# First attention of a two-layer block: modulation by chunks, shared first score tile, paired output products with a ratio of sums

### What is the reference?

```python
mod = (_silu(L0_c) @ L0_wmod).reshape(L0_c.shape[0], 6, 1, -1)
sa, ca, ga = mod[:, 0], mod[:, 1], mod[:, 2]
ga = (2 * (ga >= 0) - 1) * jnp.maximum(jnp.abs(ga), 0.25)
h = _layernorm(x, axis=-1) * (1 + ca) + sa          # 512 rows of 512
q, k, v = h @ w_q, h @ w_k, h @ w_v                 # 32, 8, 8 heads of 128
lq = h @ w_lq                                       # 128 wide
lk, lv = lq @ w_lk, h @ w_lv                        # 32 heads of 128 each
q, k, lk = rope(q), rope(k), rope(lk)
attn = causal_attn(q, repeat(k, 4), repeat(v, 4), SCALE)
lat = causal_attn(q, lk, lv, SCALE)
x = x + ga * (attn @ w_o + lat @ w_lo)
```

### Which lines change?

- The condition vector is loaded once, and TensorE spreads it over the partitions (a product with a row of ones). The first two modulation matrices are loaded in four chunks each, between weight pieces, and the modulated norm is made chunk by chunk; ScalarE writes it to the wide PSUM banks. As each chunk comes, the projections `lq`, `vT`, `q` and `k` each take their part of it (`project_first`).
- The first group's values go to the wide banks, ahead of the first scores. The pipeline begins one step earlier; filler transposes (24, 14, and 6 of 18) are gone or fewer.
- Shared and latent keys lie side by side; the 128-column tiles of both units of a head are made in one product of 256 columns.
- The maximum is taken as a minimum of the negatively scaled scores, so the separate negation goes; an exponential waits for its own tile alone.
- A latent unit's probabilities are multiplied by (sum of the shared unit / sum of the latent unit) on ScalarE before they are transposed. Both units' output products of a head then add up in one bank, and one accumulation per head and tile scales them.
- The spreading of the gate goes from VectorE (four operations) to ScalarE (one).

```diff
-    LAG = 3
+    LAG = 4
-    FIRST_STEP = -2
-    STEPS = range(FIRST_STEP, U + LAG)
-    WS, QS = 4, 4
+    FIRST_STEP = -3
+    STEPS = range(FIRST_STEP, U + 3)
+    WS, QS, OS = 4, 3, 3
...
+            def project_first():
+                for c in range(NC):
+                    pe.wait_ge(norm.lo_done[c], 1)
+                    for item in first_items:
...
+                        last = mm3(pe, bank_of(item), left, hT[:, c, :], c == 0, c == NC - 1)
...
-                for i in SCORE_ORDER:
-                    bank, at = SCORE_BANK[i]
-                    mm3(pe, ps_s[:, bank, at:at + (i + 1) * P], (qh[:, i * P:(i + 1) * P], ql[:, i * P:(i + 1) * P]),
-                        (kh[:, 0:(i + 1) * P], kl[:, 0:(i + 1) * P]), True, True).then_inc(scored, 1)
+                for i in UNIT_ORDER:
+                    bank, at = UNIT_BANK[i]
+                    rows = (qh[:, i * P:(i + 1) * P], ql[:, i * P:(i + 1) * P])
+                    if i == 0 and not latent:
+                        both = ps_s[:, bank, at:at + K * P].rearrange("p (k n) -> p k n", k=K)
+                        mm3(pe, both, rows, (kh[:, :, 0:P], kl[:, :, 0:P]), True, True).then_inc(scored, 1)
...
+            def scale_latent(u):
+                if not exists(u) or u % K == 0:
+                    return
+                act.wait_ge(ratio_done, u // K + 1)
+                for i in range(TB):
+                    row = prob[:, u % 2, SCORE_AT[i]:SCORE_AT[i] + (i + 1) * P]
+                    act.activation(row, row, ACT.Copy, scale=ratio[:, u // K % 2, i:i + 1]).then_inc(scaled, 1)
...
             def exponentials(u, tiles):
                 if not exists(u):
                     return
-                act.wait_ge(neg_done, u + 1)
                 for i in tiles:
+                    act.wait_ge(masked, TB * u + (0, 2, 1, 3).index(i) + 1 if u % K else TB * u + UNIT_ORDER.index(i) + 1)
...
             def transposes(u, pc):
...
-                pe.wait_ge(exp_done, TB * (u + 1))
+                if u % K:
+                    pe.wait_ge(scaled, TB * (u // K + 1))
+                else:
+                    pe.wait_ge(exp_done, TB * (u + 1))
...
-            def out_product(u, t):
-                if not exists(u):
-                    return
-                item = ("wo", u, t)
-                pe.wait_ge(o_lo, u + 1)
-                pe.wait_ge(split_done, piece_n["wo", u, 0] + 1)
+            def out_product(h, t):
+
+                item = ("wo", h, t)
                 wait(pe, bank_free, use[item] - 2)
-                mm3(pe, bank_of(item), oT[:, u % 2, t * P:(t + 1) * P], wo[:, u % WS, :], True, True).then_inc(proj_done, 1)
-
+                for u in range(K * h, K * h + K):
+                    pe.wait_ge(o_lo, u + 1)
+                    pe.wait_ge(split_done, piece_n["wo", u, 0] + 1)
+                    last = mm3(pe, bank_of(item), oT[:, u % OS, t * P:(t + 1) * P], wo[:, u % WS, :], u % K == 0, u % K == K - 1)
+                last.then_inc(proj_done, 1)
...
-            keep_busy(pe, ps_t[:, 0], ident, 18)
-            project(("lq", 0, 0))
+            pe.wait_ge(silu_done, 1)
+            keep_busy(pe, ps_x[:, 0], ident, 12)
+            project_first()
```

More of the change, by code:

```diff
@@ L52 @@
 SCORE_ORDER = (2, 0, 3, 1)
+UNIT_BANK = [(2, 256), (2, 0), (1, 0), (0, 0)]
+UNIT_ORDER = (2, 1, 0, 3)
 SCORE_AT = [0, 128, 384, 768]
@@ L264, in items, with products @@
             found += [("lv", g, 2 * (step - 1) + t) for t in range(2)]
+        elif step is None:
+            found += [("lv", 0, t) for t in (range(TB) if s == -1 else ())]
+        if (s + 3) % K == 0 and (s + 3) // K < HEADS:
+            found.append(("q", (s + 3) // K, 0))
         if (s + 2) % K == 0 and (s + 2) // K < HEADS:
[L266 to L269, removed]
+            found.append(("lk", (s + 2) // K, 0))
+        if (s + 3) % UB == 0 and (s + 3) // UB < GROUPS:
             found.append(("k", (s + 3) // UB, 0))
         return found
+    def products(s):
+        h, second = divmod(s - LAG, K)
+        if not 0 <= h < HEADS:
+            return []
+        if h == HEADS - 1:
+            return [] if second else [(h, t) for t in range(TB)]
+        return [(h, 2 * second + t) for t in range(2)]
     order = [("lq", 0, 0)]
     for s in STEPS:
-        order += [("wo", s - LAG, t) for t in range(TB) if 0 <= s - LAG < U] + items(s)
+        order += [("wo", h, t) for h, t in products(s)] + items(s)
     use = {item: n + 1 for n, item in enumerate(order)}
@@ L423, in _, with first_mods @@
         def _(sp):
-            sp.dma_start(silu_c[:].rearrange("p l d -> p (l d)"), a["c"].partition_broadcast(P)).then_inc(c_in, 16)
-            sp.dma_start(ident[:], a["ident"]).then_inc(ident_in, 16)
+            def first_mods(m):
+                for n in range(AHEAD):
+                    layer, j = MODS[n]
+                    sp.dma_start(mod_weights(n)[:, m], a[f"L{layer}_wmod"][j * D + m * P:j * D + (m + 1) * P]).then_inc(
+                        first_mod_in[m][n], 16)
             for t in range(TB):
@@ L442, in load @@
                 sp.dma_start(slot, weight_source(piece)).then_inc(raw_in[n % RAW], 16)
-            mod_load(0)
-            mod_load(1)
-            for piece in first_pieces[:RAW]:
+            for m in range(NC):
+                first_mods(m)
+                for piece in first_pieces[2 * m:2 * m + 2] if m < 2 else ():
+                    load(piece)
+            for piece in first_pieces[4:RAW]:
                 load(piece)
-            for n, t in k.items():
-                sp.dma_start(t[:], a[n]).then_inc(const_in, 16)
+            for n in ("cos", "sin"):
+                sp.dma_start(k[n][:], a[n]).then_inc(const_in, 16)
             for piece in first_pieces[RAW:]:
                 load(piece)
+            sp.dma_start(k["mask"][:], a["mask"]).then_inc(mask_in, 16)
             for s, found in piece_steps.items():
@@ L573, in split_pieces @@
                     split_high(piece)
-            act.wait_ge(c_in, 16)
-            act.activation(silu_c[:], silu_c[:], ACT.Silu).then_inc(silu_done, 1)
+            act.dma_start(c_row, a["c"].unsqueeze(0)).then_inc(c_in, 16)
+            act.dma_start(ident[:], a["ident"]).then_inc(ident_in, 16)
+            act.wait_ge(c_spread, 1)
+            act.activation(silu_c[:], ps_x[:], ACT.Silu).then_inc(silu_done, 1)
             norm.rows_scalar(act)
[L578 to L581, removed]
+            between = [first_pieces[2:4], first_pieces[4:5], first_pieces[5:6], []]
+            split_high(first_pieces[0])
+            split_high(first_pieces[1])
+            for c in range(NC):
+                act.wait_ge(norm.turned, TB)
+                act.wait_ge(mod_step, AHEAD * (c + 1))
+                act.activation(norm.h[:, c], norm.ps(c), ACT.Identity, bias=norm.shift[:, c:c + 1],
+                               scale=norm.scale[:, c:c + 1]).then_inc(norm.h_done[c], 1)
+                act.wait_ge(norm.h_done[c], 1)
+                act.activation(hT.hi[:, c], norm.h[:, c], ACT.Copy).then_inc(norm.hi_done, 1)
+                for piece in between[c]:
+                    split_high(piece)
+            for piece in first_pieces[6:-2]:
                 split_high(piece)
             high(("lq", 0, 0))
+            for piece in first_pieces[-2:]:
+                split_high(piece)
             for s in STEPS:
                 turning = [item for item in items(s - 1) if is_rope(item)]
-                exponentials(s, SCORE_ORDER[:2])
+                for item in items(s):
+                    if item[0] == "gate":
+                        spread_gate(item)
+                exponentials(s, UNIT_ORDER[:2])
                 if s >= U:
@@ L589, in _ @@
                 pT_high(s - 1, 0)
+                first_plain = [item for item in items(s)[:2] if item[0] in ("v", "lv")] if s < 0 else []
+                for item in first_plain if s > FIRST_STEP else ():
+                    high(item)
                 for item in turning[:1]:
@@ L593, in _ @@
                     o_high(s - 2)
-                exponentials(s, SCORE_ORDER[2:])
+                exponentials(s, UNIT_ORDER[2:])
                 pT_high(s - 1, 1)
@@ L599, in _ @@
                     swap(items(s)[0])
+                first_v = [item for item in items(s)[:1] if item[0] == "v"]
+                for item in first_v if s > 0 else ():
+                    high(item)
+                scale_latent(s)
                 split_pieces(s)
-                for item in items(s):
+                for item in items(s)[len(first_v if s > 0 else first_plain):]:
                     if is_rope(item) and not alone:
@@ L659, in modulation @@
                     dve.wait_ge(mod_step, NC * (n + 1))
[L660 to L665, removed]
+                    wait(dve, gate_ready, GATE_ITEMS.index(n))
+                    then(dve.tensor_scalar(gate_sign[:], gate_raw[:], 0.0, 2.0, ALU.is_ge, ALU.mult))
```

(124 more changed lines are left out.)

212 lines of the change are left out of this document (117 added, 95 removed).

### Where does the old version spend its time?

The page is one execution under the profiler, slowest core; times in us unless marked ns, Lnnn a source line. Parts: engine busy times, 40 slices in busy tenths (PEclk is TensorE's granted clock), DMA queues, the critical chain, the costliest instruction groups (busy, mean ns, idle before and its releaser), DMA issues. The chain is left out here.

```text
span 1098.2 us, 17573 instructions; the slowest of 8 cores (1090.7 to 1098.2 us)
## 1 busy us (share of the span) xinstructions
PE 1036.7 (94%) x5454; PEld 874.5 (80%) x5454; DVE 783.2 (71%) x1805; ACT 667.2 (61%) x1538; POOL 653.2 (59%) x512
## 2 busy tenths in 40 slices
PE   3989999999989999999999999999989997999987
PEld 2778888888878888888887888888867775888866
DVE  6248877887887788788778768867877345556557
ACT  5557756674655676477566556756638327676565
POOL 3646854773665477368557546854627626876553
PEclk8999999999989999999999899999999999899999
DMA  8202322142132213212222211221014114645462
GB/s 257 62 29 58 87 78 73 53 110 73 50 90 65 69 55 109 76 58 82 73 78 57 59 39 49 67 59 58 1 39 150 58 58 135 179 144 156 129 228 77
DMA packets 76673, 94.22 MB, mean 86 GB/s; under 512 B 5699, under 2 KB 40387, under 8 KB 76582
## 3 DMA queue, kind: packets, MB, share of 16 engines
q1 hardware_dynamic: 76582, 93.10, 28.8%
HBM read 92.56 MB, written 0.26 MB: 85 GB/s over the span
## 5 line engine op out<-in xcount | busy, mean ns | idle before, releaser
L551 ACT ACTIVATE a_prob<-a_prob,a_neg 128x384 f32<-128x384 f32 (+3 forms) x256 | 141.3, 554 | 173.4 <-DVE a_neg L680 173.4
L481 POOL TENSOR_TENSOR a_rope<-a_rope,a_sin 128x512 f32<-128x512 f32 x72 | 93.0, 1292 | 216.8 <-ACT a_rope L532 216.8
L715 DVE SCALAR_TENSOR_TENSOR all_acc<-a_ps_x,a_inv,all_acc 128x512 f32<-128x512 f32 x236 | 176.3, 747 | 25.6 <-PE a_ps_x L64 7.6
L673 DVE CUSTOM_DVE_ANT_0 a_prob<-wide_ps_wide,a_mask 128x384 f32<-128x384 f32 (+3 forms) x256 | 112.6, 484 | 47.6 <-PE wide_ps_wide L64 47.4
L62 PE MATMUL a_ps_x<-a_wo_lo,a_oT_hi 128*128 128x512 f32 x256 | 113.2, 442 | 13.0 <-DVE a_rope L623 8.9
L697 DVE TENSOR_TENSOR a_pT_lo<-a_ps_t,a_pT_hi 128x384 fp32r<-128x384 f32 (+1 forms) x192 | 108.9, 595 | 11.2 <-ACT a_pT_hi L560 5.6
L484 POOL TENSOR_TENSOR a_rope<-a_rope 128x512 f32<-128x512 f32 x72 | 94.4, 1311 | 13.6 <-DVE a_rope L623 2.9
L63 PE MATMUL a_ps_x<-a_wo_hi,a_oT_lo 128*128 128x512 f32 x256 | 101.3, 396 | 0.0
L64 PE MATMUL a_ps_x<-a_wo_hi,a_oT_hi 128*128 128x512 f32 x256 | 101.1, 395 | 0.0
L469 POOL TENSOR_TENSOR a_wo_lo<-wide_ring,a_wo_hi 128x512 fp32r<-128x512 f32 x65 | 84.7, 1302 | 23.3 <-ACT a_wo_hi L524 23.3
L843 PE MATMUL a_ps_t<-all_ident,a_prob 128*128 128x128 f32 x640 | 91.1, 273 | 3.4 <-DVE a_pT_lo L697 3.4
(11 more groups left out here) (373 smaller groups left out, 3260.2 us busy)
## 6 DMA issues: line engine op xcount, KB each, us to landing
wide_ring<-in_L_attn_w_q SPq DMA_DIRECT2D x64, 256.0 KB, 3.2
wide_ring<-in_L_attn_w_o SPq DMA_DIRECT2D x64, 256.0 KB, 2.9
all_x<-in_L_wmod SPq DMA_DIRECT2D x11, 1024.0 KB, 6.6
wide_ring<-in_L_attn_w_lv SPq DMA_DIRECT2D x32, 256.0 KB, 3.2
wide_ring<-in_L_attn_w_lo SPq DMA_DIRECT2D x32, 256.0 KB, 2.7
wide_ring<-in_L_ffn_w SPq DMA_DIRECT2D x24, 256.0 KB, 2.7
wide_ring<-in_L_attn_w_k SPq DMA_DIRECT2D x16, 256.0 KB, 3.2
wide_ring<-in_L_attn_w_v SPq DMA_DIRECT2D x16, 256.0 KB, 3.2
```

The source lines that it names most:

```text
L481: pool.tensor_tensor(swapped[:, n % 2], swapped[:, n % 2], k["sin"][:], ALU.mult).then_inc(sin_done, 1)
L551: act.activation(row, row, ACT.Exp, bias=neg[:, u % 2, i:i + 1], scale=SCALE, accum_out=total[:, u % 4, i:i + 1]).then_inc(exp_done, 1)
L673: dve.tensor_tensor_reduce(prob[:, u % 2, SCORE_AT[i]:SCORE_AT[i] + (i + 1) * P], ps_s[:, bank, at:at + (i + 1) * P], k["mask"][:, S - (i ...
L715: dve.scalar_tensor_tensor(total_to[:, t, :], bank_of(item), inv[:, u % 4, t:t + 1], total_to[:, t, :], ALU.mult, ALU.add).then_inc(bank_f ...
```

### What were the times without the change?

| | before |
|---|---|
| time, median of 3 | 1100.88 us |
| profiled execution, its own time | 1100.31 us |
| its span, slowest core | 1098.2 us |
| TensorE busy in the span | 1036.7 us (94%) |
| VectorE busy | 783.2 us (71%) |
| ScalarE busy | 667.2 us (61%) |
| GpSimd busy | 653.2 us (59%) |
| HBM read | 92.56 MB |

### Faster or slower?

Change in run time: -0.52%.

The changed kernel takes 1095.5 us (1092.35 to 1097.42) against 1100.88 us before (1100.65 to 1101.78): ratio 0.9948, 95% interval 0.9936 to 0.996. By that ratio it is 5.7 us faster, half a per cent, where 14 us were forecast.

What follows compares the result with a forecast made beforehand. TensorE was taken to set the pace through nearly all of the first attention. Shared tile 7, output waits 3 and start 7, minus stalls 1 and end 2, gave 14 us: 1087 us, range 1071 to 1100.

Steps and rivals of the forecast that it cites:

- The step that failed: On ScalarE, which gets 128 more passes over the probabilities: with half its time free, 1 us of stalls was expected.
- A second step: In the first attention, work taken from VectorE, about 95 us of accumulations plus small negations, moves no end by itself.
- Waits of the output products: Paired output products hold each bank for six matmuls, so an accumulation hides behind the next product: 3 us gained, an estimate.
- Shared score tile: Score matmuls: one 256-column triple replaces two of 128 columns in each of 32 heads, saving 0.21 us each, 7 us.
- The start: Thin stretches at 20 to 40 and 60 to 80 us: chunked modulation advances four projections together, 7 us gained.
- The end: At the end, a longer last group of products costs 2 us.
- Scaling: ScalarE's 128 passes over the probabilities, some 0.5 us each, 60 us in all, were expected to cost 1 us of stalls.
- The danger that was named: ScalarE fills in short odd steps, latent transposes wait 0.8 us in 32 heads, start clock lower: 1106 us; slower 0.14.

### Why was the prediction wrong?

The direction was right, the size was not: 14 us were forecast (1087 us, range 1071 to 1100) and 5.7 us came, at 1095.5 us. That this lies inside the range is luck: two misses of opposite sign stood against each other.

**The main cause** is a reordering on GpSimd that came with the change. At each turn of a group of four heads GpSimd makes the low half of the new group's shared keys ahead of the weight halves of the step, and stands for their high half: 4.32 us in the trace at one turn, for 0.93 us at the same turn before the change. The weight halves, and behind them the rotation of the next latent keys, come late. At that turn ScalarE stands 5.07 us for the rotation and TensorE 2.43 us for the keys; TensorE does so seven times, 17.1 us in all. With that order put back and nothing else, the mean span of the changed kernel's cores goes from 1088.5 to 1073.4 us (1077.41 us in one run): the order cost 15.1 us. The same order put into the kernel before made it slower by 2.2% (1124.72 us).

**The step that failed** is "with half of ScalarE's time free I expect 1 us of stalls". It looked for stalls on the engine that got new work, and asked how busy it is. The stall was made on an engine whose load hardly changed (GpSimd busy 59% before and after), by the order of its work. ScalarE's load did not make it: without the 128 scaling passes the seven waits stood at 17.2 us, and the span fell by 3.2 us only.

**A second step missed the other way**: that work taken from VectorE moves no end by itself, with 3 us for waits of the output products. With GpSimd's order put back the changed kernel's mean span is 21.7 us under the kernel before (1073.4 for 1095.1 us), where 14 us were forecast. By stretches, mean of four cores:

| | before | changed, old order | difference |
|---|---|---|---|
| start to the masks of unit 8 | 131.3 us | 125.8 us | -5.5 |
| masks of unit 8 to masks of unit 60 | 629.6 us | 610.2 us | -19.4 |
| from there to the last accumulation | 54.3 us | 55.5 us | +1.2 |
| the rest, which the change leaves alone | 279.9 us | 281.9 us | +2.0 |

In the last row single cores of one kernel differ by 5 us, so 2.0 us there is scatter. In the second, each matmul is counted from its start to the start of the one that follows. The terms of the forecast:

- Waits of the output products, forecast 3 us: far too small. Their 624 matmuls in the second stretch take 164.8 us before and 150.7 us with the old order, 14.1 us less. Of this 9.0 us are seven waits for VectorE's part of the rotation, listed before and not after. The rest, about 5 us, is mostly in waits too short for that list: the starts are 0.3 to 0.45 us apart, instead of the usual 0.23, 81 to 86 times before and 60 times after. That pairing, with half as many accumulations, shortened them was not isolated in a run; the 9.0 us fell to 2.9 us in the kernel before with GpSimd's new order alone.
- Shared score tile, forecast 7 us: the span grows by 4.8 us when each unit has a first tile of its own (1078.2 us for 1073.4). The mechanism held: the score matmuls of the second stretch take 102.1 us with own tiles and 94.6 us with the shared one, 7.5 us less in 26 heads, of which other matmuls give some back.
- The start, forecast 7 us: the masks of unit 8 begin 5.5 us sooner, but four heads of the pipeline lie ahead of them. The first masks of all begin at 53.8 us for 50.2 us before, 3.6 us later, and those of unit 4 at 85.4 us for 90.2 us. So this stretch gains in the first heads, not in front of them. Against the denser stretch from 20 to 40 us stands a wait of TensorE of 3.7 us that ends near 47 us.
- The end, forecast 2 us more: 1.2 us more.
- Scaling, where 1 us was given for all stalls: 3.2 us by the kernel without it, part of it at the end (53.7 us for 55.6 us in the third stretch), so it must not be added to the end's 1.2 us.

So a gain put about 8 us too low and a stall of 15 us that was not seen at all stood against each other. 21.7 - 15.1 = 6.6 us is what the spans show of the change.

The danger that was named, short odd steps in which ScalarE fills up and the latent transposes wait 0.8 us in each of 32 heads, did not come: the listed waits of this kind are 2.0 us in all, at the seven turns alone. The lower clock at the start, the other part of that danger, did come: 0.76 for 1.00 from 40 to 50 us.

The Trainium skill, in "Trainium Architecture — The Big Picture" (section "Inside one NeuronCore"), says that each engine has its own instruction stream and that the engines synchronize only through semaphores. The trace agrees: two weight halves stood behind one wait of 4.32 us, since GpSimd's stream has them in that order, and with the order put back they ran ahead of it.

### What carries over to other kernels?

On an engine that works through a fixed order, a busy share of 59% says nothing of a stall: read where each blocking wait stands, and what that is ready lies behind it. When a diff moves an operation that waits, follow the longest chain behind it through the engines, however small the edit looks. And when a bottleneck engine "never" idles by the busy share, compare the starts of its instructions too: before the change about 5 us of short waits lay in the output products that no list of waits named.

### What did the runs show of the hardware?

A wait on TensorE can cost more than its length. Cores 4 and 5 of the changed kernel run the same program and have the same seven waits; in the stretches behind the first two their rows differ (core 4, then core 5; the figure after the brackets is the granted clock):

```profile
129.00:132.00 3.00, 3.00 (x19) 2.65 (x18) 2.03 (x6) 2.60 (x7) 1.84 (x2) 1.00 0.99 352
...
225.00:228.00 3.00, 3.00 (x20) 2.66 (x19) 2.79 (x10) 1.80 (x6) 2.86 (x3) 1.00 0.95 327
```

```profile
129.00:132.00 3.00, 3.00 (x13) 2.29 (x12) 1.14 (x5) 2.98 (x6) 0.63 (x1) 0.56 0.92 211
...
225.00:228.00 3.00, 3.00 (x12) 2.46 (x11) 1.87 (x7) 2.95 (x7) 0.48 (x1) 0.50 0.47 117
```

Behind these two stands of 2.4 us core 5 works at 1.2 instead of 2.4 GHz (0.50 of full clock is 1.2 GHz), and gets 12 matmuls done where core 4 gets 20. That happens behind three of the seven waits on core 5, and behind none on core 4. The span of core 5 is 1091.5 us, that of core 4 1088.3 us, and the slowest core sets the time. In the kernel before with GpSimd's new order alone, the clock fell to half at each of the seven waits of 2.2 to 3.2 us on core 4, as here behind the one that ends at 530.52 us:

```profile
532.00:535.00 3.00, 3.00 (x11) 2.71 (x12) 2.48 (x8) 2.93 (x6) 3.00 (x3) 0.50 0.40 97
```

The same order cost 15.1 us in the kernel whose mean clock stayed (0.985 for 0.983) and 20.9 and 25.8 us in the two whose clock fell to 0.977; how much of the difference is the clock was not isolated. Likewise, in the start of the changed kernel, TensorE stands 3.7 us to 46.7 us and 3.9 us to 63.0 us, and from 40 to 50 us its clock is 0.76 where the kernel before has 1.00 and filler transposes in its program; what the filler would have given back was not run. The Trainium skill, in "TensorE: Matmul & The Clock Gate" (section "What's actually happening"), says that the throttled state is the default and activity releases it. These rows agree: the clock was below full at stands of TensorE and 1.00 where it was busy throughout, as from 140 to 300 us.
